# Fewer filler products at the start of a two-layer transformer kernel

## The chip, the cores and the metric

One Trainium2 chip, all 8 cores, each on one of the 8 sequences (512 tokens of 256 numbers). No data passes between cores. The metric is the device time of the slowest core in microseconds (us). TensorE (PE) multiplies matrices, VectorE (DVE) and ScalarE (ACT) work element by element, GpSimd (POOL) does the same more slowly, SyncE (SP) issues DMA transfers. PEld is TensorE's weight load, which overlaps its matmuls.

## The reference

```
x = x + attention0(layernorm(x), gamma, beta, w_qkv)        # 16 heads, causal, inner layer norm
x = x + ffn0(layernorm(x), w_gate, w_up, w_down)            # x and weights rounded to FP4 in blocks of 16
x = x + attention1(layernorm(x), Wq..Wo, bq..bo)            # causal window of 64 keys
x = x + ffn1(layernorm(x), w_gate, w_up, w_down)            # int weights times 1/127
```

attention0 multiplies the normalised tokens by w_qkv, forms softmax(q k^T) v for each head, and adds the result to x. Both feed-forward parts are silu(gate) * up, multiplied by w_down.

## The kernel before

The 512 tokens are two halves of 256, each of them two tiles of 128 tokens. A stage is named kind.i, where i counts the half and the layer (0 and 1 are the two halves in attention0). Each engine works through its own list of steps, written out by hand in `ORDERS`; between engines there are semaphores, and an engine that waits holds back all that stands behind in its list. `name@b` says which PSUM bank a product goes to.

`warm.n@b` in TensorE's list is no step of the computation. It puts n filler products in front of the next step of the list (`keep_warm`, L781): identity times four copies of the identity, 128x128 by 128x512 in bf16, whose result nobody reads. They go out ahead of the waits of that step.

The start, which the change touches, is this chain for tokens 0 to 255:

- POOL builds the identities; TensorE's first instruction waits for them (L765's wait on `consts_ready`).
- SP loads x. DVE and POOL form mean, variance and 1/sqrt (L710) and DVE normalises each tile (`ln.0.0.1` and `ln.0.1.1`, L1225).
- TensorE transposes a tile (`tp.0.0`, `tp.0.1`, L801; two 128x128 pieces each). DVE applies gamma and beta (L1293), ACT rounds to the high part (`xT_h`, L1038), DVE forms the low part (`xT_l`, L1299). Beside this ACT and DVE split the weight w_qkv in the same manner (`w0.0`, `w0.1`: L1038 and L1234).
- `qk.0.0` (L817) is TensorE's first real product. It needs both tiles' high and low parts and both halves of the split weight. Then `v.0` (L832) and `qk.0.1` follow, and SP copies q and k into rows (`rows`).
- POOL meanwhile builds masks and clears `rows` (`qpad.0.1`, L692). Behind these in its list stand `ln.1.1.0` (L710) for the second half's layer norm, the first FP4 work on weights (`wq.0.3`), `ln.1.0.0`, the mask `band_k` and `wq.0.7` (L597), whose result TensorE transposes in `wt.0.0` (L981).

DVE's list at the start reads `ln.0.0.1 w0.0 ln.0.1.1 tp.0.0 tp.0.1 w0.1 tp.0.1 tp.0.0`, where the first two tp are L1293 and the last two L1299. ACT's reads `w0.0 qpad.1.0 w0.1 tp.0.0 tp.0.1 qpad.1.1 qk.0.0`.

Of the kernel before, what the change touches and what calls it, by code (L numbers as in the profile page):

```python
# [119 lines left out]
def width(step):  # L120
# [8 lines left out]

ORDERS = {  # L130
    "PE": """
warm.32@0 tp.0.0@4 warm.7@0 tp.0.1@1 warm.9@0 qk.0.0@0 v.0@4 qk.0.1@2 warm.2@3 tp.1.1@7 warm.1@3 tp.1.0@4 warm.6@3
max.0.0.0@1 max.0.0.1@5 max.0.1.0@2 max.0.1.1@0 wt.0.0@3 wt.0.1@7 negmax.0.0@6 max.0.2.0@5 max.0.2.1@2 negmax.0.1@4
qk.1.0@1 max.0.3.0@4 negmax.0.2@0 qk.1.1@5 exp.0.0.0@6 exp.0.0.1@2 max.0.3.1@0 wt.1.0@3 exp.0.1.0@6 max.1.0.0@3
max.1.0.1@1 pv.0.0.0@5 pv.0.0.1 wt.1.1@6 exp.0.2.0@3 exp.0.1.1@7 max.1.0.2@5 max.1.0.3@0 out.0.0@4 pv.0.1.0@3 pv.0.1.1
negmax.0.3@7 exp.0.2.1@6 wt.2.0@5 out.0.1@3 negmax.1.0@2 wt.2.1@7 max.1.1.0@0 max.1.1.1@5 pv.0.2.0@2 pv.0.2.1
max.1.1.2@3 exp.0.3.0@0 out.0.2@5 exp.0.3.1@2 max.1.1.3@3 max.1.2.0@6 v.1@1 pv.0.3.0@2 pv.0.3.1 wt.3.0@3 max.1.2.1@6
negmax.1.1@5 exp.1.0.0@0 out.0.3@4 max.1.2.2@2 exp.1.0.2@6 exp.1.0.1@4 max.1.2.3@0 wt.3.1@3 exp.1.0.3@2 max.1.3.0@6
# [1375 lines left out]
```

How the kernel before makes its waits and increments, by code:

```python
    def link(self, ins):  # L392
        self.n += 1
        ins.then_inc(self.sem, 1)
        self.eng.wait_ge(self.sem, self.n)
# [213 lines left out]
        @block.sync  # L609
# [4 lines left out]
                kind, i = step[0], step[1]  # L614
                if kind == "xload":
                    sp.dma_start(xres[i], d["x"][i * HS:(i + 1) * HS, :].rearrange("(t p) e -> p t e", p=P))\
                      .then_inc(sems[f"x_loaded{i}"], 16)
                elif kind == "rows":
                    g = step[2]
                    c, s, heads = g // 2, att(i)[1], heads_of(g)
                    if step in begun:
                        pass
                    elif att(i)[0] == 1:
                        sp.wait_ge(*at("exp_scores", ("exp", 1, g, len(exp_jobs(1)) - 1)))
                    else:
                        sp.wait_ge(*at(f"k_padded{i}", ("kpad", i, c)))
                        sp.wait_ge(*at(f"q_padded{i}", ("qpad", i, c)))
                    for n in (1, 2) if step in begun else (0,):
                        of_q, of_k = PASSES[n]
                        sp.wait_ge(*at("qk_ready" if of_q or of_k else "qk_hi", ("qk", i, c)))
                        dst = rows[c][n:KX:KX // HD, heads, :, s * HS:(s + 1) * HS].rearrange("d h w n -> d (h w) n")
                        src = qk[c][g % 2 * GH * HD:(g % 2 + 1) * GH * HD, of_q:3 + of_k:2 + of_k - of_q, :]
                        sp.dma_start(dst.bitcast(F32), src.bitcast(F32))\
                          .then_inc(sems[f"rows_in{g}"], 16)
                    begun.add(step)
```

## Time and profile before

| | |
|---|---|
| median of 3 runs | 185.7 us (185.15 to 185.71) |
| profiled execution, its own time | 184.62 us |
| its span, slowest core (core 1) | 182.8 us, the 8 cores 180.7 to 182.8 us |
| PE, DVE, ACT, POOL busy | 94%, 79%, 61%, 52% of the span |
| granted TensorE clock of core 1 | 0.996 |
| chain that ended last, by engine | PE 75%, POOL 8%, DVE 8%, issue 3%, DMA 2% |
| fillers (L781) on core 1 | 72 matmuls, 19.2 us busy |

The span goes from a core's first to its last instruction; the time holds some launch and end besides, here 1.8 us. Busy time of PE includes the fillers, so 94% busy does not mean 94% at useful work. Matmuls overlap, so one that lasts 379 ns may follow its forerunner after 216 ns: pace is read from start to start. The row of the granted clock reads full speed from the first slice on; the pace of the fillers in the first microseconds is to be read beside it.

### The profile page before, as it was taken

To read this page: it belongs to the slowest core of one execution; us is meant where nothing else is said; L and a number is where in the kernel's file an instruction comes from. 1 tells how busy PE (TensorE), PEld (TensorE's weight loads), DVE (VectorE), ACT (ScalarE), POOL (GpSimd) and SP (SyncE) were. 2 spreads that over 40 slices of the span, in tenths; PEclk is the share of its full clock that TensorE was granted. 3 is DMA by queue.
4 is the path that set the end of the run, shared out by engine and by line. 5 is a ranking of instruction groups with operands and counts; after the bars stand their busy time and mean duration, and the time that the engine had idled before them with its cause. 6 is when DMAs were issued, how large, how long until landed. Compare 5 with 4: busy or idle time off the path is not lost.

```text
span 182.8 us, 4291 instructions; the slowest of 8 cores (180.7 to 182.8 us)
## 1 busy us (share of the span) xinstructions
PE 172.6 (94%) x1502; PEld 143.2 (78%) x1502; DVE 143.9 (79%) x326; ACT 110.8 (61%) x213; POOL 95.1 (52%) x136
## 2 busy tenths in 40 slices
PE   5998989999999999999799899899999999999993
PEld 1356669977777669878399798899898989899992
DVE  6819997999999987858989999898175585289783
ACT  5725927796797698796267354146635535654860
POOL 6681878557699858989998865235000011002000
PEclk9999999999999999999999999999999999999998
DMA  5830475557702000620000105705554000000011
GB/s 99 236 125 0 130 198 109 135 137 208 240 5 80 4 0 1 242 106 4 4 0 17 41 0 143 204 4 123 134 155 116 3 4 1 5 0 4 0 57 57
DMA packets 11860, 14.30 MB, mean 78 GB/s; under 512 B 1280, under 2 KB 10688, under 8 KB 11840
## 3 DMA queue, kind: packets, MB, share of 16 engines
q1 hardware_dynamic: 8960, 8.20, 16.2%
q10 hardware_dynamic: 1824, 3.48, 7.4%
q0 software_dynamic: 1056, 2.36, 4.1%
q8 instruction: 12, 0.20, 0.5%
q14 instruction: 8, 0.07, 0.1%
HBM read 7.15 MB, written 0.52 MB: 42 GB/s over the span
## 4 chain that ended last, share of the span: by engine, by line
PE 75%; POOL 8%; DVE 8%; issue 3%; DMA 2%; ACT 1%; SPq 0%; DVEq 0%; POOLq 0%; ACTq 0%
PE ps L923 9%; PE ps L1015 6%; PE ps L889 6%; PE ps L781 6%; PE ps L850 5%; PE ps L970 4%; PE ps L817 4%; PE ps L898 4%; PE ps L858 4%; PE ps L853 3%; PE ps L894 3%; PE ps L1028 3%; PE ps L981 2%; DMA rows<-qk 2%; PE ps L903 2%
## 5 line engine op out<-in xcount | busy, mean ns | idle before, releaser
L1335 DVE TENSOR_REDUCE negm<-ps 128x4 f32<-128x768 f32 (+4 forms) x40 | 39.3, 1000 | 6.0 <-PE ps L858 4.2
L1108 ACT ACTIVATE work<-ps 128x1024 f32<-128x1024 f32 (+3 forms) x40 | 32.3, 831 | 10.7 <-PE ps L898 6.7
L710 POOL TENSOR_TENSOR ln_rs<-ln_ve,neg_half 128x1 f32<-128x1 f32 x16 | 10.0, 626 | 50.1 <-DVE ln_ve L1221 49.7
L597 POOL TENSOR_TENSOR work<-work,q_neg 128x768 f32<-128x768 f32 (+4 forms) x18 | 17.8, 992 | 12.5 <-DVE work L594 11.4
L781 PE MATMUL ps<-identb 128*128 128x512 bf16 x72 | 19.2, 420 | 2.2 <-POOLq L665 2.2
L1038 ACT ACTIVATE work<-ps 128x256 f32<-128x256 f32 (+3 forms) x34 | 14.3, 434 | 10.7 <-PE ps L923 5.8
L587 POOL TENSOR_TENSOR work<-work,q_maxima 128x768 f32<-128x768 f32 (+4 forms) x18 | 17.8, 991 | 0.0
L923 PE MATMUL ps<-work 128*32 128x256 f32 (+3 forms) x352 | 17.0, 321 | 0.0
L781 PEld LDWEIGHTS ps<-identb 128*128 128x128 bf16 x72 | 7.5, 107 | 11.1 <-issue 3.3
L850 PE MATMUL ps<-rows 127*128 127x128 f32 (+3 forms) x64 | 15.9, 359 | 0.3 <-POOLq L690 0.3
L889 PE MATMUL ps<-rows 128*128 128x256 f32 (+1 forms) x96 | 15.9, 292 | 0.0
L591 DVE SCALAR_TENSOR_TENSOR work<-work 128x768 f32<-128x768 f32 (+4 forms) x18 | 13.1, 730 | 2.3 <-ACT work L1172 1.2
L898 PE MATMUL ps<-rows 128*128 128x192 f32 (+2 forms) x80 | 14.1, 302 | 0.0
L858 PE MATMUL ps<-rows 127*128 127x128 f32 (+1 forms) x64 | 13.6, 331 | 0.0
L594 DVE SCALAR_TENSOR_TENSOR work<-work 128x768 f32<-128x768 f32 (+4 forms) x18 | 13.3, 748 | 0.1
L889 PEld LDWEIGHTS ps<-rows 128*128 128x128 f32 x96 | 12.7, 190 | 0.8 <-issue 0.6
L898 PEld LDWEIGHTS ps<-rows 128*128 128x128 f32 x80 | 12.7, 194 | 0.0
L923 PEld LDWEIGHTS ps<-work 128*32 128x32 f32 x352 | 8.9, 109 | 4.6 <-issue 0.7
L1015 PE MATMUL ps<-xTF_h,w_first 128*128 128x256 f32 x48 | 12.0, 286 | 0.1
L858 PEld LDWEIGHTS ps<-rows 127*128 127x128 f32 x64 | 11.6, 195 | 0.1
L1015 PE MATMUL ps<-xTF_l,w_first 128*128 128x256 f32 x48 | 11.7, 279 | 0.0
L853 PE MATMUL ps<-band_q,identb 128*128 128x384 bf16 x32 | 10.7, 335 | 0.8 <-DMA rows<-qk 0.7
(153 smaller groups left out, 492.5 us busy)
## 6 DMA issues: line engine op xcount, KB each, us to landing
rows<-qk SPq DMA_DIRECT2D x48, 128.0 KB, 2.7
w_first<-in_w_gu POOLq DMA_DIRECT2D x1, 1536.0 KB, 9.2
work<-in_w_att ACTq DMA_DIRECT2D x2, 512.0 KB, 4.9
work<-in_w_qkv ACTq DMA_DIRECT2D x2, 384.0 KB, 6.1
work<-in_w_gu SPq DMA_DIRECT2D x2, 384.0 KB, 6.2
w_gu_h<-in_w_dn POOLq DMA_DIRECT2D x1, 768.0 KB, 6.1
work<-in_w_dn ACTq DMA_DIRECT2D x2, 352.0 KB, 4.4
work<-in_x SPq DMA_DIRECT2D x2, 256.0 KB, 4.6
```

Source lines behind the costliest of these rows:

```text
L587: return eng.tensor_tensor(block_pairs(xn), block_pairs(xn), q_max[w][:, 0:n // 2, :].unsqueeze(3).to_broadcast([P, n // 2, 2, BLK]), ALU. ...
L597: return eng.tensor_tensor(blocks(dst), blocks(xn), per_block(q_neg[w], xn.shape[-1] // BLK), ALU.mult)
L781: pe.matmul(ps[:, bank, :], identb[:, :], repeated(identb, 4), start=True, stop=True, skip_group_check=True)
L850: pe.matmul(cols[:, m, :], q[0:KX - 1, j, q0:q0 + P], keys[0:KX - 1, j, 0:n], start=(m % per_bank == 0), stop=False, skip_group_check=True)
L853: pe.matmul(cols[:, m, :], identb[:, :], band_q[:, half:half + 2, :], start=True, stop=False, skip_group_check=True)
L858: last = pe.matmul(cols[:, m, (t + 1) * SPAN - (hi - lo):(t + 1) * SPAN], q[0:KX - 1, j, t * P:(t + 1) * P], keys[0:KX - 1, j, lo:hi], sta ...
L889: last = pe.matmul(cols[:, m, :], keys[:, j, tile * P:(tile + 1) * P], q[:, j, lo:HS], start=(m % per_bank == 0), stop=(final and not diag ...
L898: last = pe.matmul(cols[:, m, o0:o0 + hi - lo], keys[:, j, kt * P:(kt + 1) * P], q[:, j, lo:hi], start=False, stop=(kt == key_tiles(i)[-1] ...
L923: last = pe.matmul(ps[32 * j:32 * j + 32, s, lo:hi], v_pad[:, kt, GH * g + j, :], p, start=first, stop=final, skip_group_check=True)
L1015: last = pe.matmul(by_chunk(s)[:, which, :], w_gu1[:, c, which * I1 + c1 * P:which * I1 + (c1 + 1) * P], xTF[xp][:, c, :], start=(n == 0), ...
L1108: act.activation(dst, head_columns(s, n, heads)[:, :, skip:n], ACT.Exp, scale=HD ** -0.5)\
L1335: dve.tensor_reduce(dst, src, AX_X, ALU.max, negate=True).then_inc(sems["max_done"], 1)
```

## The change

Only TensorE's list changes, and in it only the fillers: ahead of `tp.0.0` 11 in place of 32, ahead of `tp.0.1` 5 in place of 7, ahead of `qk.0.0` 8 in place of 9. Ahead of `tp.1.1` stand 3 in place of 2, ahead of `tp.1.0` none in place of 1, and ahead of `max.0.0.0` 5 in place of 6. The 15 later ones stay.

```
-warm.32@0 tp.0.0@4 warm.7@0 tp.0.1@1 warm.9@0 qk.0.0@0 v.0@4 qk.0.1@2 warm.2@3 tp.1.1@7 warm.1@3 tp.1.0@4 warm.6@3
-max.0.0.0@1 max.0.0.1@5 ...
+warm.11@0 tp.0.0@4 warm.5@0 tp.0.1@1 warm.8@0 qk.0.0@0 v.0@4 qk.0.1@2 warm.3@3 tp.1.1@7 tp.1.0@4 warm.5@3 max.0.0.0@1
+max.0.0.1@5 ...
```

TensorE's instructions from the beginning of the program to the first real product. L781 are the fillers, L801 the transposes of the first two tiles, L817 is `qk.0.0`; - stands before and + after the change:

```order
 L765 UNCONDITIONAL_BRANCH
-L781 MATMUL ps<-identb 128x512 x32
+L781 MATMUL ps<-identb 128x512 x11
 L801 MATMUL ps<-ident,work 128x128 x2
-L781 MATMUL ps<-identb 128x512 x7
+L781 MATMUL ps<-identb 128x512 x5
 L801 MATMUL ps<-ident,work 128x128 x2
-L781 MATMUL ps<-identb 128x512 x9
+L781 MATMUL ps<-identb 128x512 x8
 L817 MATMUL ps<-xT_h,w_first 128x256
```

24 fillers fewer stand ahead of the first product; nothing else moved. The second place is TensorE between the end of `qk.0.1` (L817) and the first scores `max.0.0.0` (L850), with the transposes of the second half (L801):

```order
 L817 MATMUL ps<-xT_h,w_first 128x256
-L781 MATMUL ps<-identb 128x512 x2
-L801 MATMUL ps<-ident,work 128x128 x2
-L781 MATMUL ps<-identb 128x512
-L801 MATMUL ps<-ident,work 128x128 x2
-L781 MATMUL ps<-identb 128x512 x6
+L781 MATMUL ps<-identb 128x512 x3
+L801 MATMUL ps<-ident,work 128x128 x4
+L781 MATMUL ps<-identb 128x512 x5
 L850 MATMUL ps<-rows 128x128 x4
```

Here 8 fillers stand in place of 9, and the one between the two pairs of transposes went ahead of both. The lists of the other engines are the same.

## Rows read from the trace of the kernel before

**Rows 1.** Spans of four of the cores, with the mean granted clock.

```profile
core 0: 180.7 us, clock 1.000
core 1: 182.8 us, clock 0.996
core 2: 182.3 us, clock 1.000
...
core 4: 182.5 us, clock 0.999
```

**Rows 2.** Chain that ended last, core 1, first 26 us: start, duration, what.

```profile
2.20 9.53 PE ps L781 x32
...
13.80 0.73 DVE work L1293 x2
14.52 0.52 DVE w_first L1234
15.31 0.76 DVE xT_l L1299 x2
16.16 1.66 PE ps L817 x12
...
20.35 0.57 POOL ln_rs L710
```

**Rows 3.** Timeline of PE, core 1: start, duration, what, [idle before].

```profile
11.57 0.38 PE L801 MATMUL ps<-ident,work 128*128 128x128 f32 x2
11.79 1.67 PE L781 MATMUL ps<-identb 128*128 128x512 bf16 x7
13.30 0.38 PE L801 MATMUL ps<-ident,work 128*128 128x128 f32 x2
...
21.49 0.44 PE L801 MATMUL ps<-ident,work 128*128 128x128 f32 x2 [0.41 <-DVE work L1225]
...
22.22 1.46 PE L781 MATMUL ps<-identb 128*128 128x512 bf16 x6
```

**Rows 4.** Timeline of PEld, core 1: weight loads of two fillers.

```profile
6.02 0.15 PEld L781 LDWEIGHTS ps<-identb 128*128 128x128 bf16 x1 [0.28 <-issue]
6.45 0.15 PEld L781 LDWEIGHTS ps<-identb 128*128 128x128 bf16 x1 [0.28 <-issue]
```

**Rows 5.** Timeline of PE, core 0: first fillers and first product.

```profile
2.21 8.41 PE L781 MATMUL ps<-identb 128*128 128x512 bf16 x32 [2.21 <-POOLq L665]
...
15.04 0.36 PE L817 MATMUL ps<-xT_h,w_first 128*128 128x256 f32 x1 [0.53 <-DVE xT_l L1299]
```

**Rows 6.** Timeline of PE, core 2: first product.

```profile
15.49 0.36 PE L817 MATMUL ps<-xT_h,w_first 128*128 128x256 f32 x1 [0.53 <-DVE xT_l L1299]
```

**Rows 7.** Timeline of PE, core 4: first fillers and first product.

```profile
2.21 9.88 PE L781 MATMUL ps<-identb 128*128 128x512 bf16 x32 [2.21 <-POOLq L665]
...
16.51 0.36 PE L817 MATMUL ps<-xT_h,w_first 128*128 128x256 f32 x1 [0.53 <-DVE xT_l L1299]
```

**Rows 8.** Timeline of DVE, core 1.

```profile
7.08 0.41 DVE L1225 TENSOR_SCALAR work<-work,ln_mv,ln_rs 128x256 f32<-128x256 f32 x1
...
8.32 0.41 DVE L1225 TENSOR_SCALAR work<-work,ln_mv,ln_rs 128x256 f32<-128x256 f32 x1
12.07 0.73 DVE L1293 TENSOR_SCALAR work<-ps,affine 128x128 f32<-128x128 f32 x2 [3.34 <-PE ps L801]
```

**Rows 9.** Timeline of ACT, core 1: second half of the weight split.

```profile
9.12 0.83 ACT L1038 ACTIVATE w_first<-work 128x768 fp32r<-128x768 f32 x1
```

**Rows 10.** Timeline of POOL, core 1.

```profile
12.03 1.80 POOL L692 MEMSET rows<- 128x2048 f32 x1 [0.17 <-POOL band_q L658]
17.90 0.55 POOL L710 TENSOR_TENSOR ln_rs<-ln_ve,neg_half 128x1 f32<-128x1 f32 x1 [4.06 <-DVE ln_ve L1221]
```

**Rows 11.** Timeline of PE, core 0, about 64 us: transposes of weights.

```profile
63.89 0.55 PE L981 MATMUL ps<-ident,work 128*128 128x128 f32 x3
```

**Rows 12.** The same transposes on core 1.

```profile
64.99 0.55 PE L981 MATMUL ps<-ident,work 128*128 128x128 f32 x3
```

**Rows 13.** The same transposes on core 4.

```profile
65.34 0.55 PE L981 MATMUL ps<-ident,work 128*128 128x128 f32 x3
```

More of the change, by code:

```diff
@@ L131 @@
     "PE": """
-warm.32@0 tp.0.0@4 warm.7@0 tp.0.1@1 warm.9@0 qk.0.0@0 v.0@4 qk.0.1@2 warm.2@3 tp.1.1@7 warm.1@3 tp.1.0@4 warm.6@3
-max.0.0.0@1 max.0.0.1@5 max.0.1.0@2 max.0.1.1@0 wt.0.0@3 wt.0.1@7 negmax.0.0@6 max.0.2.0@5 max.0.2.1@2 negmax.0.1@4
-qk.1.0@1 max.0.3.0@4 negmax.0.2@0 qk.1.1@5 exp.0.0.0@6 exp.0.0.1@2 max.0.3.1@0 wt.1.0@3 exp.0.1.0@6 max.1.0.0@3
-max.1.0.1@1 pv.0.0.0@5 pv.0.0.1 wt.1.1@6 exp.0.2.0@3 exp.0.1.1@7 max.1.0.2@5 max.1.0.3@0 out.0.0@4 pv.0.1.0@3 pv.0.1.1
+warm.11@0 tp.0.0@4 warm.5@0 tp.0.1@1 warm.8@0 qk.0.0@0 v.0@4 qk.0.1@2 warm.3@3 tp.1.1@7 tp.1.0@4 warm.5@3 max.0.0.0@1
+max.0.0.1@5 max.0.1.0@2 max.0.1.1@0 wt.0.0@3 wt.0.1@7 negmax.0.0@6 max.0.2.0@5 max.0.2.1@2 negmax.0.1@4 qk.1.0@1
+max.0.3.0@4 negmax.0.2@0 qk.1.1@5 exp.0.0.0@6 exp.0.0.1@2 max.0.3.1@0 wt.1.0@3 exp.0.1.0@6 max.1.0.0@3 max.1.0.1@1
+pv.0.0.0@5 pv.0.0.1 wt.1.1@6 exp.0.2.0@3 exp.0.1.1@7 max.1.0.2@5 max.1.0.3@0 out.0.0@4 pv.0.1.0@3 pv.0.1.1
 negmax.0.3@7 exp.0.2.1@6 wt.2.0@5 out.0.1@3 negmax.1.0@2 wt.2.1@7 max.1.1.0@0 max.1.1.1@5 pv.0.2.0@2 pv.0.2.1
```

## The prediction, made before the result was known

> **What bounds the kernel now.** I read the spans of the cores first. The slowest is core 1 with 182.8 us, and the cores stand 2.1 us apart though all do the same work [rows 1]. Then the chain of waits of core 1: it begins with 9.53 us of fillers, goes through DVE's work on the transposed tiles and reaches the first product at 16.16 [rows 2]. So the first 16 us end where the fillers let them, as long as their inputs are early. They are: the timeline of DVE shows the first tile normalised at 7.08 + 0.41 = 7.49 and the second at 8.32 + 0.41 = 8.73, and then DVE idle for 3.34 us until TensorE's transposes [rows 8]. The first transposes start at 11.57 [rows 3]. TensorE is late by 4.1 us for a tile that lies ready, and what it does in that time is read by nobody.
>
> The pace of the fillers shows the clock. Two weight loads on core 1 stand 6.45 - 6.02 = 0.43 us apart [rows 4]: 512 columns in 0.427 us is 1.2 GHz, the lower level, although the granted clock of this core averages 0.996 [rows 1]; the pace is the better witness here. Later, seven fillers begin at 11.79 and the next transposes at 13.30 [rows 3]: 1.51 / 7 = 0.216 us each, 2.4 GHz. How many ran at 1.2 GHz follows from the length of the first 32. On core 0 they last 8.41 us [rows 5]. Less about 0.16 of the last one's drain (0.38 seen for it less 0.22 of pace) that is 8.25; 32 at full pace are 6.91; each at the lower level adds 0.211; so 6.4 were, and the clock rose at about 2.2 + 6.4 x 0.427 = 4.9 us. On core 1 (9.53) it is 11.7 fillers and 7.2 us, on core 4 (9.88, [rows 7]) 13.3 and 7.9 us. So the moment of the rise differs by 3 us between cores of one execution, and with it the first product: 15.04, 15.49, 16.16 and 16.51 on cores 0, 2, 1 and 4 [rows 5, 6, 2, 7].
>
> Is a start that comes earlier also an end that comes earlier? The cores are a natural experiment. Certain transposes far behind start at 63.89, 64.99 and 65.34 on cores 0, 1 and 4 [rows 11 to 13]; less the first product these are 48.85, 48.83 and 48.83. A late start is passed on to the last hundredth for 49 us. From the first product to the end of the span the cores need 165.7, 166.6, 166.8 and 166.0 us (cores 0, 1, 2, 4; [rows 1, 2, 5 to 7]): again no sign that a late starter catches up, and a scatter of 1.1 us that does not come from the start.
>
> **The change, part by part.** *21 fillers fewer ahead of the first transposes.* Eleven from 2.20 at 1.2 GHz end at 2.20 + 11 x 0.427 = 6.9; with a rise as early as on core 0 they end at 2.2 + 6.4 x 0.427 + 4.6 x 0.216 = 5.9. Either way the tile, ready at 7.49, is what TensorE now waits for, 0.6 to 1.6 us, and the transposes start at about 7.55 in place of 11.57.
>
> *Two fewer ahead of the second.* At full clock: the first pair takes 0.22 (11.57 to 11.79 [rows 3]), five fillers 1.08, so the second pair starts at 8.85, after its tile at 8.73. DVE is free at 8.73, does L1293 for the first tile from 8.75, and for the second after 0.65, at 9.40 (between its L1293 at 13.80 and the w_first piece behind it at 14.44 to 14.52 lie 0.64 to 0.72 [rows 2]). From that L1293 to the first product it is 16.16 - 13.80 = 2.36 us [rows 2], all of it DVE. The weight's second half, ready on ACT at 9.12 + 0.83 = 9.95 [rows 9], is wanted at 10.05: just in time. So the first product could start at 9.40 + 2.36 = 11.76. *One fewer ahead of the product:* eight take 1.7 us from 9.1, end at 10.8 and lie beside DVE's work: nothing.
>
> *What is late next.* POOL. Its reciprocal root for the second half (L710) started at 17.90, which is 1.74 behind the first product, after 4.06 us of idle time; but ahead of it POOL clears rows until 12.03 + 1.80 = 13.83, and that does not move [rows 10]. This L710 heads the chain that shows on the path at 20.35 [rows 2]. A start of the product before 13.83 - 1.74 = 12.1 is therefore worth nothing. Floor: 12.1.
>
> *If the clock is low longer.* TensorE's gap of about a microsecond and the fewer fillers may delay the rise, or bring the lower level back. The trace of before shows no such place, so I bound it. At 1.2 GHz for the whole stretch: transposes at 7.55 to 8.0, five fillers to 10.1, the second pair ready some 0.7 later at 10.85, and DVE's 2.36 gives 13.2; the eight fillers, if all at half clock, run from 10.6 to 14.0 and are then the last to end. The nearest rows say that all cores rise after 6 to 14 fillers at half clock, which in the new order is between 4.9 and 8.2 us or little later; a rise anywhere before about 11.5 leaves 13.2 as the worst. Between 12.1 (all cores full from 7.5 on) and 13.2 (one of the eight at half clock until 11) I take 12.6 for the slowest core, the middle, as the slowest of eight is the one with an unlucky moment; 12.1 and 14.0 remain the ends.
>
> Here two rules of the Trainium skill bear on the case (TensorE: Matmul & The Clock Gate, Part 1). It says that the number of matmuls at half clock is not fixed but depends on the moment at which a kernel meets the chip's own watch of activity; the fillers of the three cores agree (6, 12 and 13 at half clock), and by this rule the new start, too, will differ from core to core. It also says that an idle engine is put back to the lower clock, which speaks against thinning out fillers: by it the 14.0 case would be reached on some core more often than I assume. No row here shows such a fall.
>
> *The second place.* Before, two fillers, 0.41 us of idle time until DVE's tile, one filler, six fillers [rows 3]. Three in front fill 0.22 of that idle time; without one in the middle and with five behind, TensorE is 0.2 to 0.4 us sooner at the first scores, where cores wait for rows or, a little later, for POOL's chain. That chain is not moved by fillers. I cost it at nothing; if TensorE were the bound there it would give 0.3 us, if the missing filler cost clock, it is in the 14.0 case.
>
> *Sum against the profiled execution.* With the largest remainder of the four cores, 166.8, the span is 12.6 + 166.8 = 179.4 in place of 182.8, -3.4 us. The execution's own time, 184.62, is 1.8 above its span, so 181.2. The median of the runs is 1.08 above that profiled time; I carry the difference over: 185.7 - 3.4 = **182.3 us**. The ends: 12.1 gives 178.9, -3.9, 181.8; 13.2 gives -2.8, 182.9; 14.0 gives 180.8, -2.0, 183.7.
>
> **Rivals.**
> *The rise comes late.* Some core has its eight fillers at half clock to the end: 183.7 as above. For it: the gaps that the change opens before the first transposes, and eight cores of which one is enough. Against it: on core 0 less than 3 us of fillers sufficed for the rise, and 11 are at least 3.7.
> *The clock falls under real work, and the kernel is slower.* If the gap keeps the lower level until after the 36 products of qk.0.0, v.0 and qk.0.1, these take twice their 1.66 / 12 = 0.14 each [rows 2]: 36 x 0.12 to 0.14 = 4.3 to 5.0 us on top of a start at 14.0. The product's end then stands where a start at 18.3 to 19.0 would put it, 1.8 to 2.5 us later than core 4's 16.51: about 187.7. The point from which it decides is a clock low until after 19 us or so; to lose at all it must be low for over 2.5 us under these products. Against it: they follow each other without a gap, denser than the fillers that raised the clock before.
> *The gain is lost downstream.* Transfers or POOL's chains could have a time of their own, as at the floor. For it: the remainders scatter by 1.1 us behind 65 us. Against it: 48.83 to 48.85 us on all cores, and nothing behind the first 14 us is started by anything but the chain itself. It would give 185.2 to 185.7.
> *More than the floor.* The runs not profiled are 1 us slower than the profiled one; if that is fillers at unluckier moments, the change removes it as well: 181.0 to 181.5.
>
> **How the numbers follow.** The forecast with its starts from 12.1 to 13.2 (181.6 to 183.0) gets 0.62, the late rise 0.14, more than the floor 0.11, the loss downstream 0.08 (half of it under 0.3%), the clock falling under real work 0.05. What a measurement can tell from no change is 0.3%, 0.56 us. Faster by more than that: 0.62 + 0.14 + 0.11 + 0.04 = 0.91, within it 0.05, slower 0.04. The range, with the late rise and most of the larger gain in it, is 181.0 to 184.1.
>
> **What the new profile would show.** Right: on every core the transposes L801 at about 7.5 to 7.6 with "idle before" ended by DVE's L1225; DVE's L1293 at 8.75 with no 3 us of idle time; the first L817 between 11.7 and 13.2, waiting for DVE's xT_l; POOL's L710 right behind its memset at 13.8 on the early cores; the L981 of rows 11 to 13 about 48.8 to 49.2 behind the first product; spans of 178 to 180. Wrong: fillers of 0.43 us of pace directly ahead of the first L817 (late rise), L817 or L832 with pieces 0.24 us apart (clock fallen under work), or a distance from first product to L981 that has grown by as much as the start has shrunk.

## The result and the profile after

The changed kernel takes 182.22 us in the median, the kernel before 185.23 us in the runs beside it and those shown above: ratio 0.983, 95% interval 0.980 to 0.986, so 3.0 us faster. A second series, run for the experiments, gave 181.79 against 185.00 us, ratio 0.981 (0.977 to 0.985). The forecast was 182.3 us and -3.4 us. A median here also counts an execution in which the cores of one die ran at a lower clock (one of the six of the changed kernel, 198.2 us, four cores at 0.85); the ratios leave such executions out.

The profiled execution took 182.12 us of its own. Its spans (the same view as [rows 1]):

```profile
core 0: 178.8 us, clock 1.000
core 1: 179.8 us, clock 1.000
core 2: 178.4 us, clock 0.998
...
core 5: 180.3 us, clock 1.000
```

The timeline of TensorE on core 1 from the fillers on, to be read against [rows 2, 3]; columns are start, duration, what, and the idle time before with what ended it:

```profile
2.20 4.66 PE L781 MATMUL ps<-identb 128*128 128x512 bf16 x11 [2.20 <-POOLq L665]
7.55 0.44 PE L801 MATMUL ps<-ident,work 128*128 128x128 f32 x2 [0.68 <-DVE work L1225]
7.82 1.24 PE L781 MATMUL ps<-identb 128*128 128x512 bf16 x5
8.90 0.38 PE L801 MATMUL ps<-ident,work 128*128 128x128 f32 x2
9.12 1.89 PE L781 MATMUL ps<-identb 128*128 128x512 bf16 x8
12.06 0.35 PE L817 MATMUL ps<-xT_h,w_first 128*128 128x256 f32 x1 [1.05 <-DVE xT_l L1299]
...
17.39 0.44 PE L801 MATMUL ps<-ident,work 128*128 128x128 f32 x2 [0.29 <-DVE work L1225]
18.42 0.44 PE L801 MATMUL ps<-ident,work 128*128 128x128 f32 x2 [0.59 <-ACT work L1038]
```

The first transposes, at 11.57 before, start at 7.55, and now it is DVE's tile that releases them. Five fillers and the next transposes lie 8.90 - 7.82 = 1.08 us apart, 0.216 each: full clock. The first product starts at 12.06 in place of 16.16. It does so on cores 1, 2, 3, 5 and 6; on cores 0, 4 and 7 it is 12.61, 12.44 and 12.61. The spread that the moment of the clock's rise had made before, 15.04 to 16.51 [rows 5, 7], is down to 0.55 us, and in this execution it has another origin. On core 0, ACT's first half of the weight split:

```profile
7.14 0.84 ACT L1038 ACTIVATE w_first<-work 128x768 fp32r<-128x768 f32 x1 [1.65 <-DMA work<-in_w_qkv]
```

The weights landed there 1.3 us later than on core 1, where the same instruction starts at 5.86. Before the change DVE had been idle for 2.3 to 3.7 us ahead of its L1293, so that a landing this late did not show.

The chain that ended last no longer begins with fillers. On the slowest core, 5, its first 30 us are POOL, DVE and a transfer (start, duration, what):

```profile
7.23 0.67 POOL ln_rs L710
...
10.04 1.16 POOL band_q L658
...
12.83 1.81 POOL rows L692
14.64 0.51 POOL ln_rs L710
...
17.59 0.41 DVE work L1225
18.11 0.93 DVE work L591
19.04 0.61 DVE qk L1310
19.67 1.14 SPq L633
...
22.77 5.93 DMA rows<-qk
28.84 0.63 PE ps L850 x4
```

Two things stand in it that the kernel before did not show. One of the seven selects that build band_q took 1.16 us in place of 0.35, so POOL's root L710 came at 14.6, where [rows 10] would have let it start at 13.83. And a copy of rows took 5.93 us from issue to landing (2.6 in the median there) and kept TensorE waiting at L850. The view of who waited for whom, core 5 (waiting, released by, us in total, times, longest):

```profile
PE ps L850 <- DMA rows<-qk: 1.7, 2, 1.2
PE ps L958 <- POOL work L597: 1.2, 1, 1.2
PE ps L817 <- DVE xT_l L1299: 1.0, 1, 1.0
PE ps L801 <- ACT work L1038: 0.6, 1, 0.6
```

The select shows itself in the source view of L658 on core 1, duration minimum, median and maximum in ns. Before the change:

```profile
L658 POOL TENSOR_SCALAR_AFFINE_SELECT band_q<-band_q x7: 345/345/353, 8.6 to 11.5; 128x192 bf16<-128x192 bf16 x7
```

and after:

```profile
L658 POOL TENSOR_SCALAR_AFFINE_SELECT band_q<-band_q x7: 345/345/1147, 8.6 to 12.3; 128x192 bf16<-128x192 bf16 x7
10.04 0.95 DVE L1234 TENSOR_TENSOR w_first<-work,w_first 128x768 fp32r<-128x768 f32 x1
```

The second line, from the timeline of DVE, is what ran beside the long one: from 10.04 to 10.99 DVE subtracts two SBUF operands, and the select that starts at 10.04 ends at 11.2. Less its own 0.35 that is 10.85, just ahead of the recorded end of the DVE instruction: it waited for DVE. Before the change the same DVE instruction ran at 14.52 [rows 2], when POOL was idle. The Trainium skill (SBUF — State Buffer, SBUF: two separate sides) says that DVE and GpSimd hold a shared pair of ports exclusively, and names a DVE instruction with two SBUF inputs against a GpSimd one that reads SBUF; by that rule the 0.8 us are the wait for the lock, and the trace agrees.

### The profile page after: what moved, and what is told of

Its sections match the earlier page's. It is cut to its first block, busy times and chain, and to the rows that moved or that the text cites. A ratio compares the mean times of both kernels' runs of the same rounds, so it can differ in the third digit from the quotient of the medians.

```text
span 180.3 us, 4241 instructions; the slowest of 8 cores (178.4 to 180.3 us)
## 1 busy us (share of the span) xinstructions
PE 167.3 (93%) x1477; PEld 140.7 (78%) x1477; DVE 144.4 (80%) x326; ACT 110.8 (61%) x213; POOL 95.5 (53%) x136
## 4 chain that ended last, share of the span: by engine, by line
PE 67%; DVE 10%; POOL 9%; DMA 5%; issue 4%; SPq 2%; ACT 1%; DVEq 0%; POOLq 0%; ACTq 0%
PE ps L923 8%; PE ps L1015 6%; PE ps L889 6%; PE ps L970 6%; DMA rows<-qk 5%; PE ps L850 5%; PE ps L898 4%; PE ps L858 3%; PE ps L853 3%; PE ps L894 3%; PE ps L1028 3%; PE ps L817 2%; POOL ln_rs L710 2%; PE ps L903 2%; PE ps L981 2%
## 5 line engine op out<-in xcount | busy, mean ns | idle before, releaser
L710 POOL TENSOR_TENSOR ln_rs<-ln_ve,neg_half 128x1 f32<-128x1 f32 x16 | 10.0, 625 | 45.9 <-DVE ln_ve L1221 45.6
L597 POOL TENSOR_TENSOR work<-work,q_neg 128x768 f32<-128x768 f32 (+4 forms) x18 | 17.8, 992 | 12.6 <-DVE work L594 11.5
L1038 ACT ACTIVATE work<-ps 128x256 f32<-128x256 f32 (+3 forms) x34 | 14.4, 435 | 10.2 <-PE ps L923 5.7
L850 PE MATMUL ps<-rows 127*128 127x128 f32 (+3 forms) x64 | 16.1, 362 | 1.7 <-DMA rows<-qk 1.7
L781 PE MATMUL ps<-identb 128*128 128x512 bf16 x47 | 13.2, 431 | 2.2 <-POOLq L665 2.2
L850 PEld LDWEIGHTS ps<-rows 127*128 127x128 f32 x64 | 9.7, 191 | 3.7 <-issue 2.8
L858 PEld LDWEIGHTS ps<-rows 127*128 127x128 f32 x64 | 11.6, 195 | 0.1
L574 DVE TENSOR_REDUCE q_maxima<-work 128x48 f32<-128x768 f32 (+4 forms) x18 | 11.0, 611 | 0.5 <-POOL work L763 0.5
```

The costliest lines, as they stand in the source:

```text
L597: return eng.tensor_tensor(blocks(dst), blocks(xn), per_block(q_neg[w], xn.shape[-1] // BLK), ALU.mult)
L710: pool.tensor_tensor(ln_rs[w][:, t:t + 1], ln_ve[w][:, t:t + 1], neg_half[:, :], ALU.pow)\
L850: pe.matmul(cols[:, m, :], q[0:KX - 1, j, q0:q0 + P], keys[0:KX - 1, j, 0:n], start=(m % per_bank == 0), stop=False, skip_group_check=True)
L858: last = pe.matmul(cols[:, m, (t + 1) * SPAN - (hi - lo):(t + 1) * SPAN], q[0:KX - 1, j, t * P:(t + 1) * P], keys[0:KX - 1, j, lo:hi], sta ...
L1038: return act.activation(dst, src, ACT.Copy)
```

## The experiments

Times are medians; the ratio is to the kernel before, run beside, with its 95% interval. "The distance to L981" is the time from the first product to the transposes of [rows 11 to 13]. Before the change it is 48.78 to 48.85 us on seven cores and 49.24 on core 6; after it, 49.01 to 49.59 on seven cores (49.23 on cores 1 and 2) and 50.56 on core 5, the one with the late copy.

**Which of the numbers carries the gain.** Only the first one changed:

```
-warm.32@0 tp.0.0@4 warm.7@0 tp.0.1@1 warm.9@0 qk.0.0@0
+warm.11@0 tp.0.0@4 warm.7@0 tp.0.1@1 warm.9@0 qk.0.0@0
```

> Only the first number is changed: 11 fillers in place of 32 ahead of the first transposes; 7, 9 and the second place as before the change. Theory (the start is passed on to the end): the first transposes start at 7.55 on all cores, two more fillers than in the changed kernel put the second transposes at 9.35 in place of 8.90, which DVE hardly feels (its second L1293 could start at 9.3), so the first product starts 0.1 to 0.5 later than the 12.06 to 12.6 of the changed kernel, and the time is 182.3 to 182.7 us. Rival (the other five numbers carry a good part of the gain, through clock or through the second place): 183.5 us or more.

183.17 us, ratio 0.987 (0.979 to 0.994). That is above the expected 182.3 to 182.7 and below the rival's 183.5; with runs from 181.4 to 184.0 the time cannot tell the two apart. The profile can in part: the first product starts at 12.49 on five cores and at 12.56 to 12.76 on three, as expected, and the L981 come at 61.50 to 62.09 on seven cores, within 0.5 us of the 61.3 to 61.6 that the changed kernel shows on its seven cores without a late copy. The eighth, core 6, has them at 63.47 and with 182.2 us the longest span; there

```profile
PE ps L850 <- DMA rows<-qk: 2.6, 2, 1.3
```

The start does what was expected; late copies of rows on one core go with the long execution.

The counterpart leaves the first number and changes the other five:

```
-warm.32@0 tp.0.0@4 warm.7@0 tp.0.1@1 warm.9@0 qk.0.0@0 v.0@4 qk.0.1@2 warm.2@3 tp.1.1@7 warm.1@3 tp.1.0@4 warm.6@3
+warm.32@0 tp.0.0@4 warm.5@0 tp.0.1@1 warm.8@0 qk.0.0@0 v.0@4 qk.0.1@2 warm.3@3 tp.1.1@7 tp.1.0@4 warm.5@3
```

> The first number stays 32; 5, 8 and the second place as in the changed kernel. Theory: two fillers fewer between the two pairs of transposes are 0.43 us on the path, the others lie beside DVE and POOL: 0.4 us faster than before, about 184.8 us. Rival (the second place or the clock carries part of the gain): 1 us or more faster than before.

184.77 against 184.92 us, ratio 0.998 (0.996 to 1.0005). Between the two pairs of transposes there are 1.30 us in place of 1.73 on every core, and the L981 follow: core 0 at 63.43 with fillers of nearly the same length as before, 63.89 then. So about 0.4 us on the path, which the time alone does not show, and not 1 us or more. The first number carries nearly all of the gain.

**Is a microsecond at the start one at the end.** 22 fillers:

```
-warm.32@0 tp.0.0@4
+warm.22@0 tp.0.0@4
```

> 22 in place of 32 ahead of the first transposes, all else as before the change. Theory: all ten that go ran at the full clock, 0.216 us each, and the tile is ready before they end; every core starts 2.16 us earlier and the whole is 2.1 us faster, 183.1 us, with the scatter of the first product over the cores (1.5 us) unchanged. Rival (a gain in the start is partly lost behind it): 1 us or less.

183.40 us, ratio 0.993 (0.987 to 0.999), so -0.2 to -2.4 us: not enough to tell 2.1 from 1. The trace tells it: the fillers last 6.29 to 7.67 us in place of 8.41 to 9.88, the first product starts at 13.23 to 14.29, still with the spread of the clock's rise, and the distance to L981 is 48.74 to 48.83 us on all cores. Up to 62 us nothing is lost.

**What fillers are good for.** Four, and then none, ahead of the first product:

```
-warm.11@0 tp.0.0@4 warm.5@0 tp.0.1@1 warm.8@0 qk.0.0@0
+warm.4@0 tp.0.0@4 warm.5@0 tp.0.1@1 warm.8@0 qk.0.0@0
```

> The changed kernel with 4 in place of 11 fillers ahead of the first transposes. Theory: the transposes still wait for DVE until 7.55, so nothing is won; the clock is not up by then, the five fillers run at 0.427 us, the second transposes come at 10.2, the eight end at 14.0 and the first product starts at 13.2 to 14.0, in part at half clock: 1.5 to 2.5 us slower than the changed kernel, about 184 us. Rival (the clock needs no more than a few fillers, or counts for nothing at the start): 182.2 us as the changed kernel.

```
-warm.11@0 tp.0.0@4 warm.5@0 tp.0.1@1 warm.8@0 qk.0.0@0
+tp.0.0@4 tp.0.1@1 qk.0.0@0
```

> The changed kernel without any filler ahead of the first product (11, 5 and 8 gone; the second place stays). Theory: transposes at 7.55 and 8.8, first product at 12 as in the changed kernel, but its products run at half clock until the clock rises, 0.24 us apart in place of 0.12 for 2 to 4 us: 1 to 2 us slower than the changed kernel, 183.2 to 184.2 us. Rival (the clock does not matter here, as POOL's chain is the bound until 23 us): within 0.5 us of the changed kernel.

With four: 183.26 us, ratio 0.992 (0.988 to 0.996). Against the changed kernel's 0.983 that is about 1.6 us slower, at the low end of the expected 1.5 to 2.5. Core 0's timeline of TensorE:

```profile
2.21 1.89 PE L781 MATMUL ps<-identb 128*128 128x512 bf16 x4 [2.21 <-POOLq L665]
7.55 0.69 PE L801 MATMUL ps<-ident,work 128*128 128x128 f32 x2 [3.45 <-DVE work L1225]
8.03 2.34 PE L781 MATMUL ps<-identb 128*128 128x512 bf16 x5
10.16 0.63 PE L801 MATMUL ps<-ident,work 128*128 128x128 f32 x2
10.59 2.18 PE L781 MATMUL ps<-identb 128*128 128x512 bf16 x8
13.44 0.36 PE L817 MATMUL ps<-xT_h,w_first 128*128 128x256 f32 x1 [0.67 <-DVE xT_l L1299]
```

Five fillers take (10.16 - 8.03) / 5 = 0.427 us each: the half clock, and it puts the second transposes at 10.16 and the product at 13.44, 0.2 us behind the place where the prediction had put a start with the clock low, 13.2. Among the eight the clock rose.

Without any: 182.97 us, ratio 0.985 (0.980 to 0.989). The interval overlaps that of the changed kernel: by time the expected 1 to 2 us slower did not show, and the rival, within 0.5 us, is not excluded. The trace of core 0 tells more:

```profile
8.74 0.69 PE L801 MATMUL ps<-ident,work 128*128 128x128 f32 x2 [0.44 <-DVE work L1225]
12.27 0.55 PE L817 MATMUL ps<-xT_h,w_first 128*128 128x256 f32 x1 [2.84 <-DVE xT_l L1299]
12.62 0.41 PE L817 MATMUL ps<-xT_l,w_first 128*128 128x256 f32 x1
12.83 0.63 PE L817 MATMUL ps<-xT_h,w_first 128*128 128x256 f32 x2
...
16.63 0.28 PE L832 MATMUL ps<-w_first,xT_l 128*128 128x256 f32 x1
16.75 0.39 PE L832 MATMUL ps<-w_first,xT_h 128*128 128x256 f32 x2
```

Products are 0.21 us apart from 12.62 on, and 0.12 from 16.63 on: real work at the half clock for 4 us, and the fillers behind it start at 18.45, 6.18 us after the first product in place of 4.22. Of these 2.0 us about half arrives: the L981 come at 62.35 in place of the 61.28 that core 0 shows in the second series of the changed kernel. POOL's L597 slid by as much, from 22.08 to 23.13, as its second root had to wait 1.04 us for DVE, and TensorE waits for it in both. So the fillers of the start, 24 of them, buy about 1 us at L981 and 0.3 to 0.6 us by the ratios, which is within their intervals; with 48, as before the change, the kernel is 2.4 us slower in the median than with none. And 4, 5 and 8 fillers are hardly better than none: the product starts 1.17 us later, at 13.44, its successors run at full clock, and the L981 come at 62.26 on core 0, against 62.35.

**Is POOL the next bound.** Five kernels move POOL's masks, which only the second layer uses. First band_q from ahead of the clearing of rows to ahead of band_k:

```
-masks.0 qpad.0.0 masks.1 ln.0.0.0 ln.0.1.0 masks.2 qpad.0.1 ln.1.1.0 wq.0.3 ln.1.0.0 masks.3 wq.0.7 tp.1.0 tp.1.1
+masks.0 qpad.0.0 masks.1 ln.0.0.0 ln.0.1.0 qpad.0.1 ln.1.1.0 wq.0.3 ln.1.0.0 masks.2 masks.3 wq.0.7 tp.1.0 tp.1.1
```

> The changed kernel with POOL's mask band_q moved from ahead of its clearing of rows to right ahead of band_k, so that the two layer-norm roots (L710) and the first FP4 steps of POOL stand ahead of it. Theory (POOL is the next bound, its order and not its sum): the root for the second half comes at 13.65 in place of 14.6, the second tiles' transposes come 1 us earlier, but wq.0.7 (L597 at 22.1) stands behind both masks and comes no earlier; time 0.5 us faster to 0.5 us slower than the changed kernel. Rival (POOL is not a bound): no change at all in any milestone on TensorE.

188.40 us, ratio 1.014 (1.009 to 1.019): 6 us worse than the changed kernel, which neither the theory nor the rival had. TensorE on core 1 in the changed kernel:

```profile
23.63 0.87 PE L981 MATMUL ps<-ident,work 128*128 128x128 f32 x6 [0.86 <-POOL work L597]
```

and with band_q behind:

```profile
28.06 1.54 PE L981 MATMUL ps<-ident,work 128*128 128x128 f32 x6 [4.28 <-POOL work L597]
```

L597 of wq.0.7 moved from 22.1 to 26.5, behind two masks in a row whose selects now run beside a full DVE (4.59 us for the seven, 3.28 before the change), and L981 to 28.06. That is 4.4 us, and the span of core 1 grew by 6.3. The rest has a cause that the second line shows: behind the wait the same six pieces take 1.54 us in place of 0.87. The granted clock of core 1 is 0.50 from 28 to 34 us, where the changed kernel has 1.00, and all eight cores average 0.978 to 0.989. So the clock fell in the wait and stayed low under real work for 3 to 6 us; that this makes up the other 2 us is an estimate, no run separates the two. My expectation had reasoned that wq.0.7 comes "no earlier" and overlooked that all of band_q now lies between the roots and wq.0.7, while the idle time that it had filled was lost. POOL is the bound here indeed, by its order. A second surprise stands at the start: the clearing of rows now runs at 7.85, and the second tile's transposes come at 9.86 in place of 8.90, though it is TensorE's list of the changed kernel.

Then both masks out of the start:

```
-... ln.0.1.0 masks.2 qpad.0.1 ln.1.1.0 wq.0.3 ln.1.0.0 masks.3 wq.0.7 tp.1.0 tp.1.1 wq.1.3 wt.0.0 ... hq.2.3.7 ln.3.0.0
+... ln.0.1.0 qpad.0.1 ln.1.1.0 wq.0.3 ln.1.0.0 wq.0.7 tp.1.0 tp.1.1 wq.1.3 masks.2 wt.0.0 ... hq.2.3.7 masks.3 ln.3.0.0
```

> The changed kernel with POOL's masks for the second layer moved out of the start: band_q behind wq.1.3, band_k behind hq.2.3.7 at about 112 us. Theory (POOL's list is the bound behind the first product): L597 of wq.0.7 comes when DVE's wq.0.6 is done, about 20 in place of 22.1, the transposes L981 at 21.5 in place of 23.6, the waits of TensorE in the first 30 us (0.9 us on POOL and 0.6 on ACT on core 1) go, and the whole is 0.5 to 1.5 us faster than the changed kernel, about 181.2 us. Rival (later transfers or the FP4 chains set the time, or the masks are missed where they went): same or slower.

> The same move of the masks in the kernel before the change. Theory (POOL becomes a bound only because the start is earlier): before the change the root of the second half waited for DVE by 4.06 us, but band_k and wq.0.7 set L981 at 27.33 there too; so it gains 0 to 0.6 us, less than in the changed kernel. Rival (the masks cost the same in both): the same gain as in the changed kernel.

184.24 us on top of the changed kernel (ratio 0.994, 0.990 to 0.997) and 187.41 on top of the kernel before (1.009, 1.005 to 1.013): 2 us worse in both, no gain in either. A small part of the theory's gain did come: TensorE no longer waits for POOL at its first L981, which come at 23.20 to 23.64 on six cores (23.63 to 24.09 in the changed kernel), though the first product starts at 12.78, 0.7 later. The expected 21.5 was far off, and the gain was paid back where band_q went. POOL on core 5:

```profile
7.87 1.80 POOL L692 MEMSET rows<- 128x2048 f32 x1
...
26.55 4.59 POOL L658 TENSOR_SCALAR_AFFINE_SELECT band_q<-band_q 128x192 bf16<-128x192 bf16 x7
31.35 0.99 POOL L755 TENSOR_TENSOR w_gu_l<-work,w_gu_h 128x384 fp32r<-128x384 f32 x1 [0.21 <-POOL band_q L658]
32.30 1.50 POOL L597 TENSOR_TENSOR work<-work,q_neg 128x768 f32<-128x768 f32 x1
```

and TensorE waits 2.4 us for that L597 at its next L981. On cores 1 and 5, after such waits of 1.9 and 2.4 us, the granted clock is again 0.50 to 0.75 for some us behind 34 us; core 7 with 2.4 us kept it. Core 5 is the slowest. The start explains the 9.86, too, on DVE:

```profile
8.67 1.14 DVE L1225 TENSOR_SCALAR work<-work,ln_mv,ln_rs 128x256 f32<-128x256 f32 x1
```

This instruction took 0.41 us before [rows 8]. It ends at 9.81, just behind POOL's memset (7.87 + 1.80 = 9.67). On every core of the three kernels that clear rows there it ends at 9.79 to 9.82, whether it starts at 8.27 or at 9.03: the same exclusion in the other direction, DVE held up by POOL, 0.4 to 1.1 us. In the kernel before the change this did not matter, for there the first product still waits for the fillers and starts at 15.3 to 16.2; the 2 us lost there are not lost at the start, and band_k_late_before below shows that the move of band_k costs nothing. What is left is the new place of band_q.

So only band_k was moved, which is the one with a free place at 112 us:

```
-... wq.0.3 ln.1.0.0 masks.3 wq.0.7 ... hq.2.3.7 ln.3.0.0
+... wq.0.3 ln.1.0.0 wq.0.7 ... hq.2.3.7 masks.3 ln.3.0.0
```

> The changed kernel with only the mask band_k moved on POOL, from ahead of wq.0.7 to behind hq.2.3.7 at about 112 us; band_q stays at 7.9. Theory (in the earlier move of both masks the gain came at L597 and was paid back by band_q standing ahead of wq.1.7): L597 of wq.0.7 comes 0.9 us earlier, at 21.2, L981 at 23.2 in place of 23.6, the steps behind it 0.4 us or more earlier, 0.4 to 1.0 us faster than the changed kernel, 181.2 to 181.8 us. Rival (POOL's list between 17 and 22 us is not what sets the products behind, or the mask is missed by exp of the second layer at 112 us): same or slower than the changed kernel.

> The same move of band_k in the kernel before the change. Theory (POOL's chain from the root L710 over band_k to L597 set L981 at 27.33 before the change too, with 0.43 us of idle time on TensorE ahead of it on core 1): 0 to 0.5 us faster than the kernel before. Rival (POOL became a bound only by the change): no gain at all here, and a gain in the changed kernel.

> The changed kernel once more, beside the kernels of this call: 182.2 us, 3.0 us below the kernel before, first product at 12.0 to 12.6 on all cores, the transposes L981 near 23.6 to 24.0 and near 61.3 to 61.6 where no copy of rows is late.

On top of the changed kernel 182.05 us against its own 181.79 in the same series (ratios 0.984, 0.979 to 0.989, and 0.981, 0.977 to 0.985): no gain that can be seen, though the intervals would leave room for the lower end of the expected 0.4 to 1.0 us. On top of the kernel before 185.07 against 185.00 (1.000, 0.997 to 1.004): none. Yet on cores 1, 5 and 7 the L981 come at 60.65 to 60.72, 0.6 us sooner than the 61.28 of the changed kernel's best core, as the theory has it. On core 0 they come at 62.08, and there TensorE waits for rows, as it does for 1.2 us on core 4, the slowest (61.80):

```profile
PE ps L850 <- DMA rows<-qk: 1.6, 1, 1.6
```

With POOL out of the way, copies of rows are what TensorE waits for on the late cores. POOL's chain is a bound for some cores; that it bounds the time is not shown. Why such a copy is late on one core and not on the other, no run here settles.

What a late copy can cost is seen in the kernel before with band_k moved: cores 1 and 2, the slowest with 184.5 us, wait 2.0 and 1.8 us for rows and then have a granted clock of 0.50 from 27 to 29 us. Core 0 waits 2.0 us as well, but keeps full clock, and its span is 183.1 us. In the kernel before, too, six of the seven executions from 186.1 to 187.2 us have a slowest core with a mean clock of 0.987 to 0.991. So a part of the scatter of the times is probably such a fall, and not the transfer alone; these executions were not profiled.

## Why the prediction was right, and where it was not

- *The fillers were the bound, TensorE late by 4.1 us for a tile that lay ready.* Right: 7.55 on all eight cores, released by DVE's L1225.
- *A microsecond at the start is one at the end.* Right up to 62 us: first_22 keeps the 48.8 us on all cores, rest_only on six (48.9 and 50.0 on the others). That all cores of the kernel before had it was read from three; core 6 had 49.24. In the changed kernel it is 49.01 to 49.59, and 50.56 on core 5.
- *First product at 11.76 by DVE's list, taken as 12.6 for the slowest core, for fear of an unlucky clock.* It is 12.06 to 12.61, but not for that reason: no core of the profile had a filler at half clock behind 7.55. (The reason exists: in the second series core 3 ran its first transposes in 0.69 us in place of 0.44 and started the product at 12.38.) DVE's two L1299 took 0.56 us each in place of the 0.42 that they take where POOL is idle, as in masks_late, and on three cores the weights landed late, where the prediction had said "just in time" of ACT without pricing a later landing. The term came out 0.5 us too large for core 5.
- *POOL clears rows until 13.83, "and that does not move"; floor 12.1.* The step that failed. It ends at 14.6, for the select beside DVE's L1234 costs 0.8 us. The price is 0.40 us: L981 stands 11.57 us behind the first product (12.06 to 23.63) in place of 11.17 (16.16 to 27.33). With band_k out of POOL's chain it is 11.0 to 11.1 on three cores, so it was that chain.
- *Largest remainder 166.8.* Core 5 needed 180.3 - 12.06 = 168.2: 0.4 for POOL, 1.3 for the late copy of rows, less 0.3 in the part behind L981. Such a copy had its wait before as well (front of L850, up to 1.0 us on other cores), but no core of that profile was hit as hard. The prediction had no term for it.
- *Sum.* Own time 182.12 where 181.2 was worked out: start 0.5 too late, remainder 1.4 too short. That the median still came out at 182.2 is owed to the 1.08 us between profiled run and median, carried over in full: with six runs the kernel before has 185.23, 0.6 above its profiled run, and the changed kernel's median lies 0.1 above its own. Two mis-sized terms and this one cancelled, and that is luck. Measured are 3.0 us, from 4.1 at the start; of the 1.1 lost behind it 0.4 are POOL's, and the rest is not traced beyond core 5's late copy.
- *The second place is worth nothing.* Not contradicted: TensorE's early fillers there end in waits for rows or for POOL. On the early cores a new wait of 0.6 us for ACT stands between the two pairs of L801, without a price in L981, which POOL sets.
- *Rivals.* The late rise, eight fillers at half clock to the end, happened on no profiled core of the changed kernel. A low clock under the first products came only without fillers, for 4 us, and even that kernel is 2.4 us faster than the one before: it cost 2.0 us there where the rival had 4 to 5, since the clock rises while the work runs, and half of it was gone by L981. Later in the kernel, however, the clock does fall, behind waits of 1.8 to 4.8 us (in four of the five kernels with moved masks); behind its start the changed kernel has no wait over 1.4 us in its profile. The loss downstream is real and small, 0.4 us of it for sure.

## What to carry to other kernels

A filler is worth at most what the real work behind it would lose at the half clock, and costs its full length as soon as the input it bridges to is ready: compare its end with the end of the producer, on every core, since the clock rises on each at a moment of its own. When an early stage is pulled forward, what slides is not only its chain: instructions of DVE and POOL that used to run alone now run side by side, and one with two SBUF inputs or a long memset can make the other wait. A step moved to where an engine was busy can cost twice, the wait of TensorE and the half clock behind it. And a milestone with a constant distance to the start shows more than a median of runs, where one late transfer on one of eight cores can decide.

## What the runs showed of the hardware

- DVE and POOL hold each other up for some pairs of instructions, in both directions: a select of 0.35 us took 1.15 beside a DVE subtraction of two SBUF tiles, and a DVE normalisation of 0.41 us took 0.78 to 1.53 beside POOL's memset of 1.80 and ended 0.12 to 0.16 us behind it on all 24 cores. It is not so for every pair: DVE's L1293, which reads PSUM, kept its 0.73 us for two beside the same memset (12.07 and 12.03, [rows 8, 10]).
- After 4 fillers and 3.45 us of idle time the clock was still low at 10.2 us; after 11 fillers and 0.5 to 1.4 us of idle time it was full on all eight cores at 7.8; in the second series it was on seven of them by 7.9. On cores 0 and 6, where it had risen among the fillers, 1.4 us of idle time had not brought the lower level back.
- Under work the clock fell behind waits of TensorE of 3.4 to 4.8 us on all eight cores of band_q_behind (granted clock 0.50 at 28 to 30 us), and behind 1.8 to 2.4 us on two cores each of masks_late and band_k_late_before and on one of masks_late_before. Other cores waited as long and kept it: 1.9 and 2.4 us in masks_late, 2.0 in band_k_late_before.
- Products of 256 columns at the half clock start 0.213 us apart and 0.118 at full clock, 1.8 times; on core 0 the 36 first ones took 2.0 us more for 4 us at half clock.
